# The tail of a state-space layer done for two tiles at once on 128 partitions

**Trace summary.** How to read it: one execution, slowest core, us unless ns; L and a number is a source line. 1 busy time by engine, 2 the same in 40 slices (tenths; PEclk the granted TensorE clock), 3 DMA queues, 4 the chain that set the end, 5 groups by cost and what they waited for, 6 DMA issues and landing times.

```text
span 11335.8 us, 162757 instructions
## 1 busy us (share of the span) xinstructions
PE 10489.1 (93%) x35816; PEld 3856.6 (34%) x35816; DVE 9567.2 (84%) x12496; ACT 7754.1 (68%) x12782; POOL 8090.8 (71%) x6558
## 2 busy tenths in 40 slices
PE   4999999999999899999999999999999999999998
PEld 1333333333333333333333333333333333333333
DVE  4555655555654699999999999999999999999999
ACT  2444344344443688888888888888888888888888
POOL 7242241340400599999999999999999999999999
PEclk9999999999999999999999999999999999999999
DMA  2011010010100344444444444444444444444444
GB/s 63 10 26 33 3 33 17 20 33 11 25 3 4 119 185 182 171 185 183 171 183 183 171 183 184 172 181 185 172 180 185 173 179 185 174 178 185 176 176 186
DMA packets 408765, 1435.32 MB, mean 127 GB/s; under 512 B 180386, under 2 KB 180514, under 8 KB 268198
## 3 DMA queue, kind: packets, MB, share of 16 engines
q1 hardware_dynamic: 408486, 1431.85, 33.7%
HBM read 1380.04 MB, written 51.62 MB: 126 GB/s over the span
## 4 chain that ended last, share of the span: by engine, by line
DVE 25%; issue 24%; PE 8%; ACT 5%; POOL 3%; DVEq 2%; POOLq 0%; ACTq 0%; DMA 0%; SPq 0%
DVE bbank L1145 11%; DVE h L1166 10%; POOL e L1042 3%; PE vbank L1349 2%; PE vbank L1348 2%; PE ybank L1400 2%; DVE qn L1135 2%; ACT L1223 1%; ACT sz L1220 1%; PE ubank L1352 1%; PE bbank L1390 1%; ACT da L1290 1%; ACT so L1258 1%; DVE dl L1124 1%; DVE yb L1131 1%
## 5 line engine op out<-in xcount | busy, mean ns | idle before, releaser
L1076 POOL TENSOR_TENSOR pr<-h,cc 128x512 f32<-128x512 f32 x4109 | 5153.2, 1269 | 542.9 <-DVE h L1166 542.9
L1166 DVE TENSOR_TENSOR_SCAN h<-da,h,bbank 128x512 f32<-128x512 f32 x3596 | 4504.8, 1264 | 0.0
L1400 PE MATMUL ybank<-pr,m_small 128*128 128x512 f32 x8212 | 4141.7, 595 | 0.7 <-POOL pr L1076 0.7
L1290 ACT ACTIVATE da<-dl,a 128x512 f32<-128x512 f32 x3599 | 2445.6, 713 | 148.8 <-DVE dl L1124 138.9
L339 DVE TENSOR_REDUCE mpart<-s 128x1 f32<-128x512 f32 x2048 | 1345.3, 686 | 1363.8 <-PE s L635 1357.7
L1145 DVE TENSOR_TENSOR bbank<-bbank,du 128x512 f32<-128x512 f32 x3597 | 2424.2, 674 | 4.3 <-POOL du L1046 2.5
L585 ACT ACTIVATE prob<-st 128x512 f32<-128x512 f32 x2048 | 1102.4, 595 | 1884.3 <-PE st L767 1850.8
L1390 PE MATMUL bbank<-bcs,selb 96*128 96x512 bf16 x3598 | 1387.3, 386 | 474.1 <-DVE h L1166 457.9
L1400 PEld LDWEIGHTS ybank<-pr,m_small 128*128 128x128 f32 x8212 | 1519.5, 191 | 830.2 <-POOL pr L1076 378.8
L281 POOL TENSOR_TENSOR qm<-qf,qh 128x512 bf16<-128x512 f32 x56 | 64.9, 1158 | 2012.6 <-ACT qh L560 2012.6
L1390 PEld LDWEIGHTS bbank<-bcs,selb 96*128 96x128 bf16 x3598 | 345.4, 96 | 2191.9 <-DVE h L1166 1790.1
(11 more groups left out here) (159 smaller groups left out, 12532.5 us busy)
## 6 DMA issues: line engine op xcount, KB each, us to landing
cc<-c_rows SPq DMA_DIRECT2D x1032, 1024.0 KB, 8.1
cc<-c_rows SPq DMA_DIRECT2D x258, 512.0 KB, 11.4
upw<-up SPq DMA_DIRECT2D x260, 256.0 KB, 10.2
xin<-x SPq DMA_DIRECT2D x128, 512.0 KB, 6.4
out<-ot SPq DMA_DIRECT2D x256, 128.0 KB, 2.3
zw<-zn_tokens SPq DMA_DIRECT2D x780, 32.0 KB, 10.5
c_rows<-crows SPq DMA_DIRECT2D x258, 36.0 KB
zn_tokens<-znb SPq DMA_DIRECT2D x64, 128.0 KB, 2.0
```

The costliest lines, as they stand in the source:

```text
L1076: pool.tensor_tensor(pr[:, n % 8, :], h[:, n, :], cc[par][:, n, :], ALU.mult).then_inc(prod_done, 1)
L1166: dve.tensor_tensor_scan(h[:, n, :], decay, inp, h[:, n, TB - 1:TB], ALU.mult, ALU.add).then_inc(scan_done, 1)
L1290: act.activation(to, dl[par][:, :], ACT.Exp, scale=a[:, n:n + 1]).then_inc(da_done, 1)
L1400: pe.matmul(ybank[:, :], w("ident"), pr[:, n % 8, :], start=False, stop=(n == S - 1))\
```

**Starting point.**

| | before |
|---|---|
| time, median of 3 | 11340.07 us |
| profiled execution, its time | 11337.67 us |
| profiled execution, its span | 11335.8 us |
| busy over the span: TensorE, VectorE, ScalarE, GpSimd | 93%, 84%, 68%, 71% |
| 9000 to 9570 us (second phase): busy TensorE | 526.72 us |
| the same stretch: VectorE | 565.60 us |
| the same stretch: ScalarE | 472.88 us |
| the same stretch: GpSimd | 529.52 us |
| granted TensorE clock in that stretch | 1.00 |

**Task.**

```python
xz = u @ in_proj_w.T;  xh, z = xz[:, :128], xz[:, 128:]
xc = silu(causal_conv4(xh) + conv_b)
dt, Bm, Cm = split(xc @ x_proj_w.T)            # 4, 16, 16 columns
delta = softplus(dt @ dt_proj_w.T + dt_proj_b)
h = h * exp(delta[:, None] * A) + (delta * xc)[:, None] * Bm[None, :]   # per position, 128 x 16
y = (h @ Cm + xc * D) * silu(z)
p = (y @ out_proj_w.T) @ proj_w.T + proj_b
p = (p - mean(p)) * rsqrt(var(p) + 1e-5) * ln_g + ln_b
out = silu(p) + u
```

**Modification.** Two tiles are kept as a pair. The second tile of a pair projects both into the two halves of pbank (one semaphore count per pair), and Square, variance, Ln, Exp, qn, Silu and residual run once per pair on 128 partitions. The variance matmul writes vbank instead of pbank, after dl has been read from vbank, and the next convolution into vbank waits for Ln. Ln and Exp move from step 11 to step 13 of the next tile (n = -3), qn from step 12 to behind step 15. yb, ures and ot are kept for two tiles or two halves. The loop body has four tiles. gavg becomes a block-diagonal 128 x 128 matrix.

```diff
@@ DVE
-                if n == 12:
-                    dve.wait_ge(rs_done, g + 1)
-                    dve.wait_ge(so_done, g + 1)
-                    dve.scalar_tensor_tensor(qn[:, :], pbank[0:64, :], pbc[:, :], rs[:, :], ALU.add,
-                                             ALU.mult).then_inc(qn_done, 1)
+            def quotient(pair):
+                dve.wait_ge(rs_done, pair + 1)
+                dve.wait_ge(add_done, pair)
+                dve.scalar_tensor_tensor(qn[:, :], pbank[:, :], pbc[:, :], rs[:, :], ALU.add,
+                                         ALU.mult).then_inc(qn_done, 1)
...
                         for n in range(K, S):
                             step(n, g, s, True)
+                            if n == S - 1 and s == 0:
+                                quotient(pair)
@@ ACT
-                    if not first:
-                        finish(tau - 2)
+                    if pair is not None:          # s == 0 only
+                        finish(pair)
...
+            def roots(pair):
+                act.wait_ge(var_mm, pair)
+                act.activation(sl[:, :], vbank[:, :], ACT.Ln, bias=w("eps")).then_inc(lnr_done, 1)
+                act.wait_ge(lnr_done, pair + 1)
+                act.wait_ge(qn_done, pair)
+                act.activation(rs[:, :], sl[:, :], ACT.Exp, scale=-0.5).then_inc(rs_done, 1)
...
+                if n == -3 and s == 0:
+                    roots(pair)
                 if n == -2:
+                    lo, shift = 64 * s, 2 + s
                     act.wait_ge(u2_done, g * 2 + 2)
-                    act.wait_ge(add_done, g)
-                    act.copy(ures[s][:, :], u2[s][0:64, 2:2 + TB]).then_inc(ures_done, 1)
-                if n == 8:
-                    act.wait_ge(pc_mm, g + 1)
-                    act.wait_ge(var_mm, g)
-                    act.activation(sq, pbank[0:64, :], ACT.Square, bias=pbc[:, :]).then_inc(sq_done, 1)
-                if n == 11:
-                    ... Ln, Exp on 64 partitions
+                    act.wait_ge(add_done, pair)
+                    act.copy(ures[pp][lo:lo + 64, :], u2[s][lo:lo + 64, shift:shift + TB]).then_inc(ures_done, 1)
+                if n == 8 and s == 1:
+                    act.wait_ge(pc_mm, pair + 1)
+                    act.wait_ge(var_mm, pair)
+                    act.activation(sl[:, :], pbank[:, :], ACT.Square, bias=pbc[:, :]).then_inc(sq_done, 1)
@@ PE
                 if n == 0:
                     pe.wait_ge(u2_done, tau * 2 + 2)
                     pe.wait_ge(dl_done, tau)
+                    if pair is not None:
+                        pe.wait_ge(lnr_done, pair + 1)
                     pe.matmul(vbank[:, :], tapw[:, 0, :], u2[par][:, 2:2 + TB], start=True, stop=False)
...
                 if n == 5:                        # now in the second tile of a pair only
                     pe.wait_ge(yb_done, g + 1)
-                    pe.wait_ge(qn_done, g)
-                    pe.matmul(pbank[0:64, :], wf[:, :], yb[:, :], start=True, stop=True).then_inc(pc_mm, 1)
-                if n == 8:
-                    pe.wait_ge(sq_done, g + 1)
-                    pe.wait_ge(rs_done, g)
-                    pe.matmul(pbank[64:128, :], w("gavg"), sq, start=True, stop=True).then_inc(var_mm, 1)
+                    pe.wait_ge(qn_done, pair + 1)
+                    for half in range(2):
+                        mm = pe.matmul(pbank[64 * half:64 * half + 64, :], wf[:, :], yb[half][:, :], start=True,
+                                       stop=True)
+                    mm.then_inc(pc_mm, 1)
+                if n == 12:
+                    pe.wait_ge(sq_done, pair + 1)
+                    pe.wait_ge(dl_done, g + 3)
+                    pe.matmul(vbank[:, :], w("gavg"), sl[:, :], start=True, stop=True).then_inc(var_mm, 1)
@@ POOL
-                if n == 4:
-                    residual(g, 1 - s, k)
+                if n == 4 and s == 0:
+                    residual(pair, 1 - pp, k)     # one add on 128 partitions, then two output DMAs
@@ every engine's loop
-                with dve.Fori(0, PAIRS) as i:
-                    for s in range(2):
-                        g = b * TPI + i * 2 + s
+                with dve.Fori(0, PAIRS // 2) as i:
+                    for u in range(4):
+                        s, pp = u % 2, u // 2
+                        g, pair = b * TPI + i * 4 + u, b * PAIRS + i * 2 + pp
```

More of the change, by code:

```diff
@@ L58 @@
     ("dtb", 128, 1), ("Alog", 128, 16), ("Dv", 128, 1), ("outp", 64, 128), ("proj", 64, 64),
-    ("projb", 64, 1), ("lng", 64, 1), ("lnb", 64, 1), ("cent", 64, 64),
+    ("projb", 64, 1), ("lng", 128, 1), ("lnb", 128, 1), ("cent", 64, 128),
 ]
@@ L868, in mamba_phase @@
         wf = sb("wf", [P, 64])
-        pbc = sb("pbc", [64, 1])
+        pbc = sb("pbc", [P, 1])
         aexp = sb("aexp", [P, S])
@@ L875, in mamba_phase @@
         u2 = [sb(f"u2{i}", [P, TB + 4]) for i in range(2)]
-        ures = [sb(f"ures{i}", [64, TB]) for i in range(2)]
+        ures = [sb(f"ures{i}", [P, TB]) for i in range(2)]
         xc = [sb(f"xc{i}", [P, TB]) for i in range(2)]
@@ L892, in mamba_phase @@
         l2 = e1
-        yb = sb("yb", [P, TB])
+        yb = [sb(f"yb{i}", [P, TB]) for i in range(2)]
         sl = sb("sl", [P, TB])
[L895 to L900, removed]
+        rs = sb("rs", [P, TB])
+        qn = sb("qn", [P, TB])
+        so = qn
+        ot = [sb(f"ot{i}", [P, TB]) for i in range(2)]
         h = sb("h", [P, S, TB])
@@ L998, in spread @@
                   .then_inc(b_in[par], 16)
-            sp.sem_inc(out_dma[1], 16)
+            sp.sem_inc(out_dma[1], 32)
             load(0, 0, 0)
@@ L1007, in _ @@
             with sp.Fori(0, B) as b:
-                with sp.Fori(0, PAIRS) as i:
-                    for s in range(2):
-                        g = b * TPI + i * 2 + s
-                        spread(g + 2, s, b * PAIRS + i + 2, False)
-                        sp.wait_ge(u_mm, g + 3)
[L1014 to L1020, removed]
+                with sp.Fori(0, PAIRS // 2) as i:
+                    for u in range(4):
+                        s, pp = u % 2, u // 2
+                        g, pair = b * TPI + i * 4 + u, b * PAIRS + i * 2 + pp
+                        spread(g + 2, s, pair + 2, False)
+                        sp.wait_ge(u_mm, g + 3)
+                        load(g + 4, i * 4 + u + 4, s)
+                        if s == 1:
+                            sp.wait_ge(add_done, pair + 2)
+                            for half in range(2):
+                                sp.dma_start(out[b, :, bass.ds((i * 4 + pp * 2 + half) * TB, TB)],
+                                             ot[pp][64 * half:64 * half + 64, :]).then_inc(out_dma[pp], 16)
+            for pp in range(2):
+                sp.wait_ge(out_dma[pp], 32 * (TILES // 4 + pp))
             for s in range(2):
@@ L1046, in prep, with post, residual @@
                     pool.tensor_tensor(du[par][:, :], dl[par][:, :], xc[par][:, :], ALU.mult).then_inc(du_done, 1)
-            def post(n, g, s, k):
-                if n == 4:
-                    residual(g, 1 - s, k)
[L1052 to L1058, removed]
+            def post(n, s, pair, pp, k):
+                if n == 4 and s == 0:
+                    residual(pair, 1 - pp, k)
+            def residual(pair, q, k):
+                pool.wait_ge(so_done, pair + 1)
+                pool.wait_ge(ures_done, pair * 2)
+                pool.wait_ge(out_dma[q], k * 32)
+                pool.tensor_tensor(ot[q][:, :], so[:, :], ures[q][:, :], ALU.add).then_inc(add_done, 1)
             def inputs(k, g, par, count, first):
@@ L1083, in _ @@
             with pool.Fori(0, B) as b:
-                with pool.Fori(0, PAIRS) as i:
-                    for s in range(2):
-                        g = b * TPI + i * 2 + s
+                with pool.Fori(0, PAIRS // 2) as i:
+                    for u in range(4):
+                        s, pp = u % 2, u // 2
+                        g, pair, k = b * TPI + i * 4 + u, b * PAIRS + i * 2 + pp, b * (PAIRS // 2) + i
                         for n in range(K, S):
@@ L1089, in _ @@
                         for n in range(K):
-                            step(n, g + 1, 1 - s, b * PAIRS + i + s + 1, False)
-                            post(n, g, s, b * PAIRS + i)
+                            step(n, g + 1, 1 - s, pair + s + 1, False)
+                            post(n, s, pair, pp, k)
                             prep(n, g + 2, s)
-            residual(TILES, 1, TILES // 2)
+            residual(TILES // 2, 1, TILES // 4)
         @block.vector
@@ L1097, in _ @@
             dve.memset(h[:, :, TB - 1:TB], 0.0).then_inc(ini_v, 1)
-            dve.memset(qn[:, :], 0.0).then_inc(ini_v, 1)
+            dve.memset(pbank[:, :], 0.0).then_inc(ini_v, 1)
             dve.memset(ures[1][:, :], 0.0).then_inc(ini_v, 1)
@@ L1107, in _ @@
             dve.tensor_copy(wg[:, :], bbank[1][0:64, 0:64]).then_inc(ini_v, 1)
```

(109 more changed lines are left out.)

**Estimate beforehand.** The prediction took VectorE to bound the second phase, busy 565.60 of 570 us. Its terms gave 11340 - 82 - 56 = 11202 us; as some of the second might be lost, 11212 us was likeliest, range 11188 to 11275 us.

**Effect.** New time over old: 1.017, so slower.

The kernel takes 11531.72 us (median of 4 runs, 11529.81 to 11534.98) against 11338.88 us for the kernel before in the same comparison: ratio 1.017, 95% interval 1.0155 to 1.0185. It is 193 us slower; 11212 us was forecast.

The account below looks back on a forecast made before the run.

Parts of the forecast that it names:

- sum of 11202 us: Whole kernel: 11340 us less 82 us for saved qn and 56 us for the wait before row 10's scan.
- two savings on VectorE: Second phase: 128 qn products of 0.64 us dropped, 82 us, and a 0.44 us wait per pair gone, 56 us.
- 128 of 256 qn vanish: 82 us, all on the engine that sets the end.: VectorE, second phase: one normalisation product per two tiles instead of two, saving 128 x 0.64 = 82 us.
- off that path: Residuals saved on GpSimd and the second variance matmul saved on TensorE were taken as not on VectorE's path.
- I expect the 0.44 us wait to go: 56 us.: VectorE before row 10's scan, once per two tiles: ScalarE loses a Square or Silu, saving 128 x 0.44 us.
- It fits by half a microsecond: ScalarE's decay of row 15, after later Ln and Exp, ends about 8519.0, before its scan is due at about 8519.5.
- The rival that the prediction named: TensorE late with the variance, Ln and Exp holding VectorE about 1.3 us per pair: 11424 us; chance of slower 0.08.

**Why the prediction was wrong.**

The forecast was 11212 us, from a sum of 11202 us with two savings on VectorE; the kernel took 11532 us, against 11339 before. Two steps failed: the sum has no term for the longer loop (158 us), and it counts what VectorE is spared as time won, though VectorE then had to wait for GpSimd (172 us). Together they are the 330 us between the sum and the measured time; with VectorE's loop back at two tiles the kernel took 11374 us, which splits them.

**The main cause of the loss is the length of VectorE's loop body, for which the prediction had no term.** The change made every engine's loop body four tiles long instead of two. With VectorE's loop alone at four tiles, in the otherwise old kernel, the time rose from 11339 to 11571 us, with a pause of 2.9 us on average per turn; with VectorE's loop alone back at two tiles, the changed kernel fell from 11532 to 11374 us and the pause was gone. So 158 of the 193 us hang on it, 2.5 us for each of 64 turns. The pause stands at the first instruction of the body and comes with 320 more packets of instructions over the run, 5 per turn; with VectorE's body back at two tiles no packet was loaded between 4200 and 11300 us. In the turn looked at, one packet lies inside the pause, in both kernels with the long body. That VectorE pauses to load instructions is read from these packets; what the runs show by themselves is that the length of its body makes both. The Trainium skill, "Runtime: NRT & Kernel Launch", section "Instruction fetch mechanics", says that a taken branch whose target is outside the small window of loaded instructions forces a fetch before the engine can go on. By that rule a body that is too long for the window pays at its branch back, and the trace agrees (2.84 us at the branch, none for the short body).

**"128 of 256 qn vanish: 82 us, all on the engine that sets the end."** qn is the product of the normalisation on VectorE; 0.64 us each is right, but they are not time won. VectorE was busy 565.6 of 570 us and hardly waited, so the prediction took every other engine for having time to spare, and put GpSimd "off that path". In every second tile GpSimd was already 0.09 us late with du (its product of the step size dl and the input), as the kernel before with only du taken one step earlier shows: 11325 us against 11339. GpSimd's own timeline of before shows du from 8518.22 for 1.27 us, that is until 8519.49:

```profile
8514.54 3.74 POOL L1076 TENSOR_TENSOR pr<-h,cc 128x512 f32<-128x512 f32 x3
8518.22 1.27 POOL L1046 TENSOR_TENSOR du<-dl,xc 128x512 f32<-128x512 f32 x1
```

and VectorE's product with it started at 8519.53, 0.04 us later:

```profile
8517.11 2.43 DVE L1166 TENSOR_TENSOR_SCAN h<-da,h,bbank 128x512 f32<-128x512 f32 x2
8519.53 0.70 DVE L1145 TENSOR_TENSOR bbank<-bbank,du 128x512 f32<-128x512 f32 x1
```

In the other tile of the pair du ended at 8548.58 and was used at 8549.07, so there a saving has 0.49 us to fill before it too meets du. No run tried that tile by itself. The saved qn stood behind step 12, between dl (which GpSimd needs for du) and the product of step 15 (which needs du). In the tile without time to spare one taken away became a wait of the same length: the kernel before with every second qn cut to 8 columns took 11337 us against 11339, with 0.52 us less of qn and 0.52 us of waiting for du. In the changed kernel both old qn leave this stretch and one comes back behind step 15, where it costs its full 0.64 us. Per pair of tiles: two qn saved, 1.28 us, the wait for ScalarE saved, 0.44, one qn spent, 0.64, two waits for du, 0.71 + 0.66. That is 0.29 us more, 128 x 0.29 = 37 us, and with VectorE's loop back at two tiles 35 us were measured. With qn moved ahead of the product that waits for du, it filled the wait, and the kernel took 85 us less than with the short loop alone.

**"I expect the 0.44 us wait to go: 56 us."** VectorE's wait for the decay of row 10 went (54.0 us in total before, 1.3 after), but by the sum per pair above this time too was handed on to the wait for du.

**"It fits by half a microsecond"** (Ln and Exp behind the variance, which now waits for vbank to be free). It fitted: the changed kernel shows no wait of VectorE for the decay of row 15, and none for the root between 4100 and 11500 us. The rival that the prediction named, TensorE late with the variance, gave 11424 us and was not what happened.

**The sum of 11202 us** is nearly what the kernel reaches once both hindrances are gone: with VectorE's loop at two tiles and du taken one step earlier in GpSimd's order it takes 11199.80 us. That it is so close is in part luck: du taken earlier is worth 14 us without the change, so the change itself is worth 11325.47 - 11199.80 = 126 us there and not 138, and 12.6 us of new waits, put down to TensorE, stand in the list of that kernel. Besides the missing term for the loop, the step of the argument that failed is the one from "this engine is busy 99%" to "what it is spared shortens the run".

**What to carry to other kernels.**

Before counting a saved instruction, look between which two waits it stands, and how long ahead of its use the other engine's result was there: where the use follows 0.04 us behind the result, the instruction is filler, even on an engine that is 99% busy. That margin has to be read in every tile of the loop body, since it can differ (0.04 and 0.49 us here). An instruction taken out should leave a stretch that does not wait for someone else, or the other engine's order has to be moved with it (here one line, 174 us). Unrolling a loop further is no neutral edit: look at the instruction queue's packets and at a pause at the first instruction of the body, and let each engine have its own trip count.

**What the runs showed of the hardware.**

- VectorE's loop body of four tiles cost a pause at each turn, 2.6 us on average in the changed kernel (3.1 at most) and 2.9 in the old one (3.6 at most), and 5 instruction packets, 41 kB. Its body of two tiles cost no pause that the trace shows. The bodies of ScalarE, GpSimd and TensorE stayed at four tiles in the changed kernel without the pause, and no packet was loaded between 4200 and 11300 us.
- qn took 0.717 us (mean) on 64 partitions and 0.725 us on 128.
- The releaser that the trace names need not be the cause: the 1.08 us wait in the middle of the long body was put down to TensorE's bbank, and became a wait of 0.66 us for du when only VectorE's loop was shortened.
